# A mixture-of-experts layer beside linear attention on eight cores: another order of the routed visits, of the steps ahead of the attention, and a shorter close

### Which function is being tuned?

```python
xn = layernorm(x)                                  # 4 x 2048 tokens of 2048
out = x + attention(xn) + ffn(xn)

def attention(x):                                  # linear attention, 16 heads, 4 key/value heads of 128
    q, k, v = x @ Wq.T, x @ Wk.T, x @ Wv.T         # then rope on q and k
    qf, kf = elu(q) + 1, elu(k) + 1
    # state += k v^T ; z += k ; out = (q . state) / (q . z + eps), token by token
    return out @ Wo.T

def ffn(x):                                        # E = 8 experts, TOP_K = 2, I = 1408, SI = 5632
    shared = (silu(x @ sw_gate) * (x @ sw_up)) @ sw_down
    combine = normalized top-2 softmax of x @ router_w.T
    routed = sum_e combine[:, e] * ((silu(x @ w_gate[e]) * (x @ w_up[e])) @ w_down[e])
    return routed + sigmoid(x @ shared_gate_w) * shared
```

### Which lines change?

The routed visits come in another order: the visit of 144 slots, then those of 288, 320 and 384, are merged with the attention, and those of 512 and 448 slots with the shared part, with the two smallest visits among them in other places. The cost that merge gives to a gate-and-up step of one of the three smallest visits is 1.0 in the first half and 4.0 in the second, where it was 2.8 for all. CLOSE is 10 and no longer 12. In the front, six value projections of the own tokens and no longer eight lie in the loop over the token chunks, each two chunks later than before; top-2, ranking, the turns of the prefix, the slot tables and the first rope steps have other places, and the clearing of the routed part's rows is a step of its own (kz) with its own semaphore.

```diff
--- before.py
+++ after.py
@@ -69,35 +69,43 @@
 NIDX = NGU + NDA + 4
 ABSENT = 64
 
-ORDER = [0, 1, 2, 8, 3, 4, 5, 9, 6, 10, 7]
+ORDER = [8, 7, 6, 5, 0, 1, 9, 2, 3, 10, 4]
+LOOP_V = 6
 EARLY = 4
-CLOSE = 12
+CLOSE = 10
 
 
 def make_schedule():
-    front = [("mv", i, 0) for i in range(TCH)]
-    front.append(("t2", 0, 0))
-    beside = {0: [], 1: [("px", 3, 0)], 2: [("rk", 0, 0), ("gr", 0, 0), ("ps", 6, 0)], 3: [("px", 4, 0), ("gr", 1, 0)],
-              4: [("pd", 6, 0), ("ps", 7, 0)], 5: [("pd", 7, 0), ("px", 5, 0), ("gr", 2, 0)], 6: [],
-              7: [("px", 6, 0), ("gr", 3, 0)]}
+    front = [("mv", i, 0) for i in range(LOOP_V)]
+    front += [("t2", 0, 0), ("mv", 6, 0), ("rk", 0, 0), ("gr", 0, 0), ("mv", 7, 0), ("ps", 5, 0)]
+    beside = {0: [], 1: [("pd", 5, 0), ("px", 3, 0), ("gr", 1, 0), ("ps", 6, 0)], 2: [], 3: [("px", 4, 0), ("gr", 2, 0)],
+              4: [("pd", 6, 0), ("ps", 7, 0)], 5: [("pd", 7, 0), ("px", 5, 0), ("gr", 3, 0)], 6: [],
+              7: [("px", 6, 0)]}
     for i in range(8):
         front += [("mk", i, 0), ("pt", i // 2, i % 2)] + beside[i]
-    for i in range(4):
-        front += [("pv", i, 0), ("pt", 4 + i // 2, i % 2)]
+    turns = [("pt", i, hh) for i in range(4, TCH) for hh in range(2)]
+    for i in range(TCH):
+        front.append(("pv", i, 0))
         if i == 1:
-            front.append(("px", 7, 0))
-    front += [("pv", 4, 0), ("pt", 6, 0), ("pt", 6, 1), ("pv", 5, 0), ("pt", 7, 0),
-              ("pv", 6, 0), ("pt", 7, 1), ("tk", 0, 0), ("kt", 0, 0), ("ro", 0, 0), ("pv", 7, 0), ("ro", 0, 1)]
+            front += [("px", 7, 0)]
+        for _ in range(2 if i == 4 else 1):
+            if turns:
+                front.append(turns.pop(0))
+        if i == 1:
+            front += [("tk", 0, 0), ("kt", 0, 0)]
+        if i >= 2:
+            front.append(("ro", 0, i - 2))
+    front.append(("kz", 0, 0))
     for i in range(8):
         front.append(("pk", i, 0))
-        if i < 3:
-            front += [("ro", 0, 2 * i + 2), ("ro", 0, 2 * i + 3)]
-        if i == 2:
+        if i < 2:
+            front.append(("ro", 0, i + 6))
+        if i == 1:
             front.append(("ex", 0, 0))
-        if i == 4:
+        if i == 3:
             front.append(("fx", 0, 0))
-        if i >= 4:
-            front.append(("ro", 1, i - 4))
+        if i >= 3:
+            front.append(("ro", 1, i - 3))
 
     main = []
     turn = 0
@@ -106,9 +114,9 @@
         if i >= 19:
             main += attention_step(turn)
             turn += 1
-        if i < 2:
-            main += [("ro", 1, 2 * i + 4), ("ro", 1, 2 * i + 5)]
-        if i == 1:
+        if i < 3:
+            main.append(("ro", 1, i + 5))
+        if i == 2:
             main.append(("ex", 1, 0))
         if i == 3:
             main.append(("fx", 1, 0))
@@ -185,7 +193,7 @@
 def cost(step):
     kind, a, _ = step
     if kind == "rg":
-        return 2.8
+        return 2.8 if a < NE else 1.0 if a in ORDER[:EARLY] else 4.0
     if kind == "rd":
         return 1.5 if a < NE else 0.5
     return {"q": 2.0, "ro": 0.25, "sa": 0.4, "sb": 0.4, "as": 0.7, "an": 1.5, "af": 0.8, "wo": 3.8, "rx": 1.0,
@@ -212,7 +220,7 @@
 POS = {step: n for n, step in enumerate(SCHED)}
 assert len(POS) == len(SCHED)
 
-GROUPS = {"px": 0, "t2": 0, "gr": 0, "ex": 0, "fx": 0, "xo": 0, "cb": 0, "gy": 0, "kt": 0, "ps": 0, "pd": 0, "rg": 2, "sg": 4, "sd": 4}
+GROUPS = {"px": 0, "t2": 0, "gr": 0, "ex": 0, "fx": 0, "xo": 0, "cb": 0, "gy": 0, "kt": 0, "ps": 0, "pd": 0, "kz": 0, "rg": 2, "sg": 4, "sd": 4}
 STEP_GROUPS = [GROUPS.get(k, 1) for k, _, _ in SCHED]
 GROUP0 = [sum(STEP_GROUPS[:n]) for n in range(len(SCHED) + 1)]
 
@@ -528,6 +536,7 @@
         s_pvar, s_pdev, s_pn = sem("prefix_variances"), sem("prefix_deviations"), sem("prefix_normalized")
         s_d2, s_e2, s_cmb, s_sig = sem("top2_diff"), sem("top2_exp"), sem("choice_ready"), sem("gate_sigmoid")
         s_route, s_hot, s_tok = sem("slots_ready"), sem("slots_marked"), sem("token_table")
+        s_clr = sem("rows_cleared")
         s_ones = sem("ones_ready")
         s_cs, s_csm = sem("rope_prefix_loaded"), sem("rope_main_loaded")
         s_min, s_exp, s_fin = sem("rope_min"), sem("rope_exp"), sem("rope_done")
@@ -808,18 +817,18 @@
                 ln_turn(ct)
                 if ct >= 1:
                     router(ct - 1)
-                if ct >= 2:
-                    v_project(POS[("mv", ct - 2, 0)], "mv", ct - 2)
+                if ct >= 4:
+                    v_project(POS[("mv", ct - 4, 0)], "mv", ct - 4)
             router(TCH - 1)
-            v_project(POS[("mv", TCH - 2, 0)], "mv", TCH - 2)
+            v_project(POS[("mv", 4, 0)], "mv", 4)
             logits_turn()
-            v_project(POS[("mv", TCH - 1, 0)], "mv", TCH - 1)
+            v_project(POS[("mv", 5, 0)], "mv", 5)
 
             for n, (kind, a, b) in enumerate(SCHED):
                 p = PIECE0[n]
                 if kind in ("mk", "pk", "q"):
                     project(n, kind, a)
-                elif kind == "pv":
+                elif kind == "pv" or kind == "mv" and a >= LOOP_V:
                     v_project(n, kind, a)
                 elif kind == "pt":
                     prefix_turn(n, a, b)
@@ -910,7 +919,6 @@
             prefix_statistics(4)
             v.memset(ap(OAB, VPRE + 128, [129, TCH * KVH], [1, 1]), 1.0).then_inc(s_ones, 1)
             keep_logits(TCH - 1)
-            prefix_statistics(5)
             v.wait_ge(s_lturn, 1)
             v.tensor_copy(LG[:, :], PS[4][:, 256:256 + TCH * 9]).then_inc(s_lg, 1)
 
@@ -1083,7 +1091,6 @@
                 v.drain()
                 v.tensor_scalar(rt(128, 128 + NBLK), rt(0, NBLK), 0.5, float(1 << 20), ALU.is_lt, ALU.mult)
                 v.scalar_tensor_tensor(rt(192, 192 + NBLK), rt(NBLK, 2 * NBLK), 128.0, rt(0, NBLK), ALU.mult, ALU.add)
-                v.memset(VB[:, HR0:XROW0 + 2 * DM], 0.0)
                 v.drain()
                 v.scalar_tensor_tensor(TOKC[:, :], rt(192, 192 + NBLK), -1.0, rt(128, 128 + NBLK),
                                        ALU.add, ALU.add).then_inc(s_tok, 1)
@@ -1093,6 +1100,10 @@
                 v.reciprocal(T2[:, 16:24], T2[:, 16:24])
                 v.drain()
                 v.tensor_tensor(T2[:, 24:32], T2[:, 24:32], T2[:, 16:24], ALU.mult)
+
+            def clear_rows(n):
+                v.wait_ge(s_grp, GROUP0[n])
+                v.memset(VB[:, HR0:XROW0 + 2 * DM], 0.0).then_inc(s_clr, 1)
 
             def rope(n, batch, i):
                 cos, sin = cst(batch == 1, i % 2)
@@ -1219,6 +1230,8 @@
                         place_tokens()
                 elif kind == "kt":
                     keep_tokens(n)
+                elif kind == "kz":
+                    clear_rows(n)
                 elif kind == "ro":
                     rope(n, a, b)
                 elif kind == "fx":
@@ -1322,20 +1335,20 @@
             for ct in range(TCH):
                 if ct + 1 < TCH:
                     deviation((ct + 1) * 4, s_var, ct + 2, s_dev)
-                if ct >= 3:
-                    keep_v(POS[("mv", ct - 3, 0)], "mv", ct - 3)
+                if ct >= 5:
+                    keep_v(POS[("mv", ct - 5, 0)], "mv", ct - 5)
                 if ct >= 4:
                     prefix_deviation(ct - 4)
                 keep_turned(ct)
-            for ct in range(TCH - 3, TCH):
+            for ct in range(TCH - 5, LOOP_V):
                 keep_v(POS[("mv", ct, 0)], "mv", ct)
-                if ct < TCH - 1:
-                    prefix_deviation(ct - 1)
+                if ct == 4:
+                    prefix_deviation(4)
 
             for n, (kind, a, b) in enumerate(SCHED):
                 if kind in ("mk", "pk", "q"):
                     keep_raw(n, kind, a)
-                elif kind == "pv":
+                elif kind == "pv" or kind == "mv" and a >= LOOP_V:
                     keep_v(n, kind, a)
                 elif kind == "pd":
                     prefix_deviation(a)
@@ -1417,6 +1430,7 @@
                 k = XORD[(j, sub)]
                 if k == 0:
                     g.wait_ge(s_tok, 1)
+                    g.wait_ge(s_clr, 1)
                     g.wait_ge(s_grp, after(("pt", TCH - 1, 1)))
                 if k >= NXR:
                     g.wait_ge(s_grp, after(("rx", XROWS[k - NXR][0], 2 * XROWS[k - NXR][1] + 1)))
```

### Where does the old version spend its time?

The page is one execution under the profiler, slowest core; times in us unless marked ns, Lnnn a source line. Parts: engine busy times, 40 slices in busy tenths (PEclk is TensorE's granted clock), DMA queues, the critical chain, the costliest instruction groups (busy, mean ns, idle before and its releaser), DMA issues.

```text
span 2179.1 us, 29901 instructions; the slowest of 8 cores (2133.3 to 2179.1 us)
## 1 busy us (share of the span) xinstructions
PE 1986.2 (91%) x12776; PEld 1100.3 (50%) x12820; DVE 585.7 (27%) x1149; ACT 333.0 (15%) x569; POOL 553.9 (25%) x616
## 2 busy tenths in 40 slices
PE   4998899997778777999999999998899998999999
PEld 3654564554643334654565465444464444654444
DVE  4665444435421111111122211012110012210453
ACT  3432233222210001111100110100001100011000
POOL 1100332332321223212222232233322332221320
PEclk7999999999999888999999999999999998999999
DMA  9920799997999544998999999933899535999994
GB/s 250 207 54 20 123 169 178 161 169 160 168 175 185 114 97 83 171 163 176 159 162 148 175 164 167 170 53 66 148 169 175 105 68 93 170 166 197 236 219 152
DMA packets 117778, 326.08 MB, mean 150 GB/s; under 512 B 29008, under 2 KB 29520, under 8 KB 113552
## 3 DMA queue, kind: packets, MB, share of 16 engines
q0 software_dynamic: 88128, 259.20, 72.0%
q1 hardware_dynamic: 29520, 64.98, 9.2%
HBM read 622.87 MB, written 43.65 MB: 306 GB/s over the span
## 4 chain that ended last, share of the span: by engine, by line
PE 72%; DMA 18%; DVE 3%; issue 2%; POOL 2%; another core or an unknown queue 1%; ACT 1%; DVEq 1%; SPq 0%; ACTq 0%
PE ps L785 27%; PE ps L801 13%; PE ps L756 11%; PE ps L771 7%; PE ps L614 5%; PE ps L730 4%; DMA RING<-w_down_b,IDX 4%; DMA RING<-sw_gate_up 3%; DMA RING<-w_gate_up,IDX 3%; DMA VB<-x_prefix 2%; DMA RING<-sw_down_b 2%; POOL RING L1385 2%; PE ps L630 2%; DMA y_slots<-VB 1%; DMA OA<-x_main 1%
## 5 line engine op out<-in xcount | busy, mean ns | idle before, releaser
L785 PE MATMUL ps<-XN,RING 128*128 128x512 bf16 x2816 | 621.0, 382 | 6.3 <-DMA RING<-sw_gate_up 5.8
L785 PEld LDWEIGHTS ps<-XN,RING 128*128 128x128 bf16 x2816 | 275.9, 98 | 338.5 <-issue 9.8
L756 PE MATMUL ps<-VB,RING 128*128 128x0 bf16 x3872 | 360.4, 245 | 43.5 <-DMA RING<-w_gate_up,IDX 22.0
L1385 POOL DMA_INDIRECT RING<-w_gate_up,IDX x242 | 248.0, 1025 | 489.7 <-PE ps L785 143.7
L756 PEld LDWEIGHTS ps<-VB,RING 128*128 128x128 bf16 x3872 | 306.1, 98 | 96.8 <-DMA RING<-w_gate_up,IDX 28.8
L801 PE MATMUL ps<-RING,A 128*128 128x512 bf16 x1408 | 314.7, 385 | 12.2 <-DMA RING<-sw_down_a 8.6
L771 PE MATMUL ps<-RING,VB 128*128 128x0 bf16 x1452 | 223.9, 298 | 10.3 <-DMA RING<-w_down_b,IDX 5.1
L801 PEld LDWEIGHTS ps<-RING,A 128*128 128x128 bf16 x1408 | 138.3, 99 | 184.1 <-issue 15.4
L1184 DVE TENSOR_TENSOR A<-A,ps 128x512 bf16<-128x512 f32 x88 | 60.5, 688 | 597.5 <-PE ps L785 597.5
L771 PEld LDWEIGHTS ps<-RING,VB 128*128 128x128 bf16 x1452 | 105.8, 99 | 113.4 <-DMA RING<-w_down_b,IDX 7.1
L1176 DVE TENSOR_TENSOR VB<-GSR,ps 128x512 bf16<-128x512 f32 (+7 forms) x121 | 62.1, 513 | 346.4 <-PE ps L756 261.8
(11 more groups left out here) (177 smaller groups left out, 1184.5 us busy)
## 6 DMA issues: line engine op xcount, KB each, us to landing
RING<-sw_gate_up POOLq DMA_DIRECT2D x88, 512.0 KB
y_slots<-VB SPq DMA_DIRECT2D x81, 256.0 KB
RING<-sw_down_a POOLq DMA_DIRECT2D x32, 512.0 KB
OA<-x_main SPq DMA_DIRECT2D x8, 1024.0 KB, 17.7
VB<-x_prefix SPq DMA_DIRECT2D x8, 1024.0 KB, 10.7
RING<-wq_oc POOLq DMA_DIRECT2D x16, 512.0 KB
RING<-wo_fq POOLq DMA_DIRECT2D x16, 512.0 KB
OA<-x_main SPq DMA_DIRECT2D x32, 256.0 KB, 8.7
```

The costliest lines, as they stand in the source:

```text
L756: ins = t.matmul(PS[FILL[n][half][0]][:, 0:nt].shape_from_register(shape_of(j, 0)), piece(p + half)[:, ic * 128:(ic + 1) * 128], VB[:, XR0 ...
L785: ins = t.matmul(PS[FILL[n][2 * tt + half][0]][:, :], piece(p + half)[:, ic * 128:(ic + 1) * 128], XN[:, ic * NT + tt * 512:ic * NT + tt * ...
L1385: g.indirect_dma_start(piece(n, width), None, src.ap(), bass.IndirectOffsetOnAxis(ap=IDX[:, col:col + 1], axis=0), bounds_check=last, oob_ ...
```

### How fast was the old version?

| what | value |
|---|---|
| time, median of 3 runs | 2164.65 us (2160.45 to 2167.33) |
| the profiled execution's own time | 2181.21 us |
| its span on the slowest core (7) | 2179.1 us |
| spans of the eight cores | 2133.3 to 2179.1 us |
| PE busy | 1986.2 us, 91% |
| DVE, ACT, POOL busy | 27%, 15%, 25% |
| chain that ended last | PE 72%, DMA 18%, DVE 3%, issue 2%, POOL 2% |

### What was predicted before the run?

The prediction took PE to set the end, with the DMA the limit among the attention's full visits. Its terms, -50 -10 -10 +25 +3 -3, summed to -45 us, so 2120 us, range 2075 to 2165.

### Did it help?

New time over old: 1.0126, so slower.

| | before | after |
|---|---|---|
| time, median of 4 runs | 2165.99 us (2160.45 to 2175.57) | 2192.43 us (2189.47 to 2203.27) |
| ratio, 95% interval | | 1.0126 (1.0076 to 1.0177) |
| span of the profiled execution | 2179.1 us (core 7) | 2187.3 us (core 3) |
| PE busy | 1986.2 us | 1992.9 us |
| PE, DMA in the chain that ended last | 72%, 18% | 73%, 17% |

The kernel became 1.26% slower.

What follows compares the result with a forecast made beforehand.

Steps and rivals of the forecast that it cites:

- returning work and crowding: Second half: full visits get fewer shared steps each where the DMA share is already 1.03, and work comes back; 20 to 25 us lost.
- Narrower matmuls save 10 us early: First half: fewer columns per matmul take perhaps 10 us more from it, but they and the stores come back later.
- Fifty of 101 us of idle time go: Between 230 and 890 us: empty visit first, three full visits spread over the output projection too; about 50 us of idle PE go.
- A cost of 4.0 thins the late empty visits: Second half: more shared steps between the empty visits' steps, where PE idles 15 and 20 us, should save 10 us.
- The close costs 3 us: End of the run: a close two steps shorter crowds the last gathers and stores, but the DMA has room; 3 us lost.
- The front gains 3 us: Front, at 170 to 230 us, where PE idles 9 us: a gain of about 3 us.
- The rival that the prediction called strongest: DMA-bound second half gives back 60 us, output projection stalls, only 30 us won there: about 2190 us; chance of slower 0.11.

### Why was the prediction wrong?

The forecast was 2120 us, from 50 us of idle time won beside the attention, 10 from narrower matmuls, 10 at the late empty visits and 3 in the front, less 25 us of returning work and crowding and 3 at the end. The kernel took 2192.43 us against 2165.99, 1.26% slower (1.0076 to 1.0177).

**The main cause is the swap of sizes: it moved work into the second half, won almost no idle time where it left, and cost idle time where it arrived.** With the large visits put back beside the attention, and all else as changed, the kernel stood at 1.0003 of the kernel before (0.9932 to 1.0075, from two executions) instead of 1.0126; beside the shared part PE then idled 35.4 us and not 51.9, at a clock of 0.986 and not 0.978, and beside the attention and the output projection 82.0 us and not 85.5. With the new order alone, the old costs and the old close, it was 2.2% slower.

- *Narrower matmuls save 10 us early and return later, with the stores.* The mechanism was right, the term was mis-sized fivefold. On core 3 the routed matmuls and row turns beside the attention lost 52 us, 16 in gate and up, 32 in down, 4 in turns (the transposes of the gathered rows), and those beside the shared part gained 51. The forecast counted columns and not blocks: the small experts (221 to 255 tokens) fill two blocks of 128, the large (260 to 289) three, and in the down projection every filled block is 44 matmuls of 512 columns, whatever its tokens. Behind the attention the run grew by 56 us on the mean of the cores, where 25, and 3 at the end, had been put.
- *Fifty of 101 us of idle time go, since the empty visit comes first and the three full visits are spread over more work.* This is the step that failed. The attention and the output projection together took 51 us less, which looks like the forecast, but that is the moved work: their idle time fell only from 96.8 to 85.5 us. The hole of the empty visit moved to the start, where PE idled 14 us of 60 at a clock of 0.80; waits of gate-and-up matmuls for their weights beside the attention fell from 17.0 to 1.1 us, but waits of the output projection for its own rose from 9.7 to 21.6 us (means of the eight cores). A visit loads the same weights however few its tokens, so moving the small ones next to the attention took matmuls away from a stretch that was short of them against the DMA, and only 12 stores of 256 KB of the transfers: the 3 gathers that left with them were those of fourth blocks, which hold no tokens. With the large visits kept there and only the empty one moved first, under the new costs, the idle time was 82.0 us, so the mechanism was worth some 15 us and not 50.
- *A cost of 4.0 thins the late empty visits and saves 10 us.* Their gate-and-up steps did get better, from 8.2 us of idle to 3.2 for the two (means of seven cores, as the next figures). But behind each the next visit had eight row turns instead of six, packed between four one-column steps, and there idle time and slow clock rose from about 31 to 42 us. With shared steps put between those turns the 42 became 18 and the kernel stood at 1.0066 of the kernel before (1.0030 to 1.0102). With the old cost of 2.8 for all gate-and-up steps, and nothing else undone, the changed kernel stood at 1.0152 (1.0070 to 1.0234), its half with the attention 18 us longer and its run behind that 7 us shorter: the new costs helped in the first half, and the 4.0 saved nothing in the second. The loss behind the empty visits was not in the forecast at all.
- *The close costs 3 us, as the DMA has room at the end.* This term was too small: with the short close alone the kernel was 0.58% slower (0.11% to 1.04%), 13 us. The traces place 5 us in the parts behind the output projection and 3 us between the last matmul and the end, and the mean of the cores is 9 us longer; why the slowest core lost more stays open. The kernel with the large visits back beside the attention kept the short close and was no slower than the kernel before, so the terms don't simply add up.
- *The front gains 3 us.* PE reached the first gathered row 2 us later than before, not earlier. In the loop over the token chunks, waits for the value weights fell from 14.1 to 4.2 us, but waits for normalized rows rose from 15.1 to 27.9: the projections had only been filling time in which PE waits for VectorE anyway. With the front alone the ratio was 1.0071 (0.9983 to 1.0159), which settles nothing beyond the trace.
- *The rival that the prediction called strongest* was 2190 us, because the second half becomes bound by the DMA and gives back 60 us, while the output projection's loads stall and leave 30 us of gain. Its time was right, and the waits of the output projection for its weights did rise, as said above. But the DMA share beside the shared part fell, from 0.86 to 0.81, so the way by which it lost the rest was another: moved work and the turns behind the empty visits.

What stays open: the two profiled executions differ by 8 us and the medians by 26. The mean span of the eight cores is 2165 us in the runs of the kernel after and about 2147 in six runs of the kernel before on one chip and 2154 in ten on another, so some 11 to 18 us are common to all cores; the slowest core stands some 6 us further from that mean. Which stretch holds what the traces don't show wasn't settled.

### What carries over to other kernels?

When a stretch gets shorter, compare its idle time before calling it a gain: here 51 us went from one half, only 11 of them idle time, and 56 us appeared in the other. Where weight transfers bind and not matmuls, give that stretch the items with the most arithmetic for the same bytes (here that order stood 1.2% lower than the other), and count arithmetic in the units in which it is issued (blocks of 128 rows), not in tokens. Behind an item without work, check what the next one must prepare: its chain of short steps through one buffer has nothing to hide behind.

### What did the runs show that was not expected?

- Places of little PE work cost twice. In the 41 us behind the first late empty visit PE idled 14 us, and the clock granted stood at 0.76 of full speed on the mean of that stretch, so at the lower of its two levels, 1.2 GHz and not 2.4, for about half of it. With shared matmuls between the turns the stretch took 81 us and had a clock of 1.00 and 4 us idle.
- Many matmuls don't mean a full clock. At 230 to 290 us after the change, where the first empty visit runs its gate-and-up steps with one column each, the clock was 0.80 although 532 matmuls were issued, more than in any other 60 us shown; 352 of them were such one-column ones.
- The same step waited differently by core. The eighth row turn behind the first late empty visit waited 1.9 to 5.4 us on cores 0 to 3 and 0.8 us on cores 4 to 7, though a gather with nothing to move lay before it on the core looked at; the cause stays open.
